# Second loop's attention: v times gate before the product, residual by a unit matrix, output copied once

## Chip, core and metric

One Trainium2 chip, one of its NeuronCores. The metric is the device time of one execution in microseconds (us). All arithmetic in the part that changes is float32.

## What is computed

Two layers run on x of 16 rows x 512 tokens x 256 features. Each layer normalizes, modulates, applies an attention-like mixer, and adds it through a gate; then it does the same with a second mixer. The change lies in the last step of the second layer: three tree-routed networks give q, k and v of each row, and softmax attention over them is gated and added to x. Cut to that:

```
def _L1_ffn_ref(x, ...):
    q = _fff(x, q_node_w, ...)
    k = _fff(x, k_node_w, ...)
    v = _fff(x, v_node_w, ...)
    scale = 1.0 / np.sqrt(LATENT).astype(np.float32)
    attn = jax.nn.softmax(jnp.einsum('bqd,bkd->bqk', q, k) * scale, axis=-1)
    return jnp.einsum('bqk,bkd->bqd', attn, v)
...
h = _layernorm(x, axis=-1) * (1 + cb) + sb
x = x + gb * _L1_ffn_ref(h, ...)
```

The gate gb has one value per row and feature, and is the same for all 512 tokens of a row.

## The kernel before

The program is written out engine by engine, with semaphores between them; no scheduler orders anything. It has three parts: a first loop over four rounds of four rows (all of layer 0, and layer 1 up to its second mixer, whose input x goes to memory), a middle part (routing of the tokens, and the three networks over sorted tiles of tokens, whose outputs also go to memory), and the second loop, which the change touches. All three networks' outputs are gathered back by token with indirect transfers.

The second loop has eight rounds (`ROUNDS_C`) of two rows (`NSC`, index `s`). A row has four of the eight PSUM banks, `bank_c(s, 0..3)`, each 128 partitions x 512 values. In SBUF, x lies feature-major as `[128, 2, 512]` (two halves of the features on the partitions, tokens along the line); q, k and v lie token-major as `[128, 4, 256]` (four tiles of 128 tokens). One round, with the lines of the kernel:

- POOL gathers q, k (L811, waits for the transposes of the round before) and v (waits for the v products of the round before). SP loads x for the next round (L677), once the last transposes of the present one are done (`o_tok`).
- TensorE turns q and k to feature-major, 16 transposes a row (L1851). ScalarE copies q out (L1089), VectorE copies k (L1481).
- TensorE makes the scores, four tiles of 128 tokens by 512 a row (L1859, recorded at the helper's line L1512). VectorE takes each tile's maximum (L1486) and scales it (L1490), ScalarE takes the exponential with the sum beside it (L1094).
- After all maxima VectorE takes reciprocals (L1495) and scales the probabilities (L1499).
- TensorE turns the probabilities, 16 transposes a row (L1866), ScalarE copies them out (L1099).
- TensorE multiplies with v (L1873, recorded at L1512). v is the stationary operand, the turned probabilities move, 512 columns at a time, so the result is feature-major, in banks 0 and 1 of the row.
- VectorE multiplies by the gate and adds x (L1505), one instruction for each half of the features, with the gate as a value per partition.
- TensorE turns the sum to token-major, 8 transposes a row (L1881), into banks 2 and 3. ScalarE copies those out (L1104) and issues the store (L1108).

Each engine takes its own instructions strictly in the order in which they are written, row 0 ahead of row 1 in each step. At the end of a round TensorE waits until ScalarE has copied the last output (L1884), so rounds do not overlap on TensorE. A semaphore's name in this loop is often an older one used on: `pv_done` (v products done) is `out1_done`, `p_held` (turned probabilities copied) is `solve_back`, `x4_done` (residual added) is `x3_done`, `o_tok` is `o_turned`, `c_loaded` (x loaded) is `b_loaded`, `c_mod` (the round's modulation copied, L1478) is `mod_held`.

A float32 product is recorded as two instructions on TensorE, a transpose as one.

Of the kernel before, what the change touches and what calls it, by code (L numbers as in the profile page):

```python
# [19 lines left out]
ALU = mybir.AluOpType  # L20
# [8 lines left out]
P = 128  # L29
B, T, D = 16, 512, 256  # L30
NS = 4
NSC = 2
ROUNDS, ROUNDS_C = B // NS, B // NSC
K2 = D // P
# [106 lines left out]
def build(nc, x_in, w_in, wout_in, wnode_in, w1_in, w2_in, wmod_in, cond_in, scal_in, mats_in, slim_in, tabs_in, route_in, path_in,  # L141
          x2_rows, x3_rows, xin, yout, out):
    with ExitStack() as ctx:
# [124 lines left out]
        def take_c(n):  # L268
            used[0] += n
            assert used[0] <= MEM, used[0]  # L270
            return mem_c[:, used[0] - n:used[0]]
# [56 lines left out]
        for s in range(NSC):  # L328
            r = Row()
            r.x = take_c(K2 * T).rearrange("p (k t) -> p k t", k=K2)  # L330
            r.tok = [take_c(K2 * T).rearrange("p (t d) -> p t d", t=TT) for _ in range(NETS)]
            r.vtok = r.tok[2]
            r.nets = [take_c(K2 * T).rearrange("p (k t) -> p k t", k=K2) for _ in range(2)]
            r.out = take_c(K2 * T).rearrange("p (t d) -> p t d", t=TT)
            r.small = take_c(4 * TT).rearrange("p (a t) -> p a t", a=4)
            rows_c.append(r)
        assert used[0] <= htok_at + TILES * D
# [24 lines left out]
        def bank_c(s, k):  # L362

            return ps[:, 4 * s + k]
# [217 lines left out]
        pv_done = out1_done.in_second_loop(NSC, 1)  # L582
        x4_done = x3_done.in_second_loop(NSC, 1)
        o_tok = o_turned.in_second_loop(NSC, 1)
        o_tok_held = out1_gated.in_second_loop(NSC, 1)
# [41 lines left out]
        def _(sp):  # L627
# [53 lines left out]
            for it in range(0, ROUNDS_C - 1):  # L681
                for s in range(NSC):
                    sp.wait_ge(o_tok.sem, o_tok.at(it, s))
                    load_last(it + 1, s)
# [150 lines left out]
        def _(act):  # L835
# [249 lines left out]
            with act.Fori(0, ROUNDS_C) as it:  # L1085
# [15 lines left out]
                for s in rows:  # L1101
                    act.wait_ge(o_tok.sem, o_tok.at(it, s))
                    act.wait_ge(c_stored[s].sem, it * 16 + 16)
                    nc.scalar.activation(rows_c[s].out.rearrange("p t d -> p (t d)").rearrange("p (b n) -> p b n", b=K2),  # L1104
                                         ps[:, 4 * s + 2:4 * s + 4], ACT.Copy).then_inc(o_tok_held.sem, 1)
                for s in rows:
# [7 lines left out]
        def _(dve):  # L1114
# [361 lines left out]
            with dve.Fori(0, ROUNDS_C) as it:  # L1476
                rows = range(NSC)
                nc.vector.tensor_copy(mod[:, 0:NSC, :], modpairs[:, it]).then_inc(c_mod.sem, 1)  # L1478
                for s in rows:
                    dve.wait_ge(qk_turned.sem, qk_turned.at(it, s))  # L1480
                    nc.vector.tensor_copy(rows_c[s].nets[1], ps[:, 4 * s + 2:4 * s + 4]).then_inc(k_held.sem, 1)  # L1481

                for t in range(TT):
# [3 lines left out]
                    for s in rows:  # L1487
                        dve.wait_ge(smax.sem, smax.at(it, s, t))
                        r = rows_c[s]
                        nc.vector.tensor_scalar(r.small[:, 1, t:t + 1], r.small[:, 0, t:t + 1], -QK_SCALE, None, ALU.mult).then_inc(smax_scaled.sem, 1)  # L1490
                for t in range(TT):
                    for s in rows:
# [3 lines left out]
                    for s in rows:  # L1496
                        dve.wait_ge(srecip.sem, srecip.at(it, s, t))
                        r = rows_c[s]
                        nc.vector.tensor_scalar(r.prob[:, t], r.prob[:, t], r.small[:, 3, t:t + 1], None, ALU.mult).then_inc(sprob.sem, 1)  # L1499
                dve.wait_ge(c_mod.sem, c_mod.at(it, 0))  # L1500
                for s in rows:
                    dve.wait_ge(c_loaded[s].sem, it * 16 + 16 * (ROUNDS + 1))
                    dve.wait_ge(pv_done.sem, pv_done.at(it, s))
                    for k in range(K2):
                        last = nc.vector.scalar_tensor_tensor(rows_c[s].x[:, k], bank_c(s, k), md(s, 1, GB, k), rows_c[s].x[:, k], ALU.mult, ALU.add)  # L1505
                    last.then_inc(x4_done.sem, 1)
                dve.wait_ge(x4_done.sem, x4_done.at(it, NSC - 1))

        @block.tensor
        def _(pe):  # L1510
# [333 lines left out]
            with pe.Fori(0, ROUNDS_C) as it:  # L1844
                rows = range(NSC)
                for s in rows:
                    pe.wait_ge(qk_in[s].sem, it * 16 * 2 * TT + 16 * 2 * TT)
                    for net in range(2):
# [19 lines left out]
                for s in rows:  # L1868
                    pe.wait_ge(v_in[s].sem, it * 16 * TT + 16 * TT)
                    pe.wait_ge(p_held.sem, p_held.at(it, s))  # L1870
                    for m in range(K2):
                        for kt in range(TT):
                            last = mm(bank_c(s, m), rows_c[s].vtok[:, kt, m * P:(m + 1) * P], rows_c[s].probT[:, kt], kt == 0, kt == TT - 1)  # L1873
                    last.then_inc(pv_done.sem, 1)

                for s in rows:
                    pe.wait_ge(x4_done.sem, x4_done.at(it, s))
                    for t in range(TT):
                        for k in range(K2):
                            at = t * D + k * P  # L1880
                            last = nc.tensor.transpose(bank_c(s, 2 + at // T)[:, at % T:at % T + P], rows_c[s].x[:, k, t * P:(t + 1) * P], mat("ident"))  # L1881
                    last.then_inc(o_tok.sem, 1)

# [108 lines left out]
```

## Time and profile before

| | us |
|---|---|
| median of 3 runs | 3399.28 |
| lowest, highest | 3397.07, 3404.95 |
| the profiled execution | 3399.26 |
| its span, first to last instruction | 3397.3 |
| TensorE busy in the span | 2615.7 (77%) |
| VectorE busy | 1927.9 (57%) |
| ScalarE busy | 1312.0 (39%) |
| POOL busy | 1282.9 (38%) |

The busy shares are means over all parts of the program; the second loop is its last 381 us. The profile names lines, tiles and engines: PE is TensorE (PEld its weight loads), DVE VectorE, ACT ScalarE, POOL GpSimd, SP the queue that issues loads. `mem_c` is the block of SBUF that all tiles of the second loop lie in, `ps` is PSUM, so rows are told apart by their lines. The chain of waits follows the work that ended last back to the start, at each step to what released it or to the instruction before it on its engine. "PEclk" is the clock that TensorE was granted, as a share of 2.4 GHz.

### The profile page before, as it was taken

How to read it: one execution, taken by the hardware profiler on the slowest of the kernel's cores; microseconds unless marked ns; L12 is line 12 of the kernel's file. 1: busy time of each engine (PE TensorE's matmuls, PEld its weight loads, DVE VectorE, ACT ScalarE, POOL GpSimd, SP SyncE). 2: the span in 40 equal slices, each digit the busy share in tenths (PEclk: the TensorE clock that was granted, in tenths of full speed). 3: DMA queues.
4: the chain of work that ended last, by engine and by line, in shares of the span. 5: the costliest groups of instructions: out<-in, count | busy, mean ns of one | idle time of the engine just before them, and what ended most of it. 6: DMA issues, size and time to landing. Idle time of an engine off the chain costs nothing.

```text
span 3397.3 us, 132643 instructions
## 1 busy us (share of the span) xinstructions
PE 2615.7 (77%) x57720; PEld 1843.7 (54%) x57721; DVE 1927.9 (57%) x4288; ACT 1312.0 (39%) x3099; POOL 1282.9 (38%) x1797
## 2 busy tenths in 40 slices
PE   5896678889658888965888895588780688888887
PEld 4443577544358754434874443487450577765454
DVE  2458965365895626589552668865560354543323
ACT  2346155334515543451544354154330233333332
POOL 0329233141814314181422427142126771035541
PEclk9998576899766699976669997677885788989999
DMA  8500000100000110000010000001303685633432
GB/s 301 184 25 1 3 1 25 50 1 25 1 3 1 37 39 1 25 1 3 1 50 26 1 25 2 2 1 50 138 25 158 234 275 193 208 124 117 122 111 63
DMA packets 148686, 225.48 MB, mean 66 GB/s; under 512 B 11441, under 2 KB 124401, under 8 KB 147953
## 3 DMA queue, kind: packets, MB, share of 16 engines
q1 hardware_dynamic: 72432, 96.82, 8.7%
q10 hardware_dynamic: 57600, 75.51, 6.2%
q0 software_dynamic: 18432, 50.36, 4.4%
q8 instruction: 121, 1.98, 0.2%
q14 instruction: 101, 0.82, 0.1%
HBM read 109.39 MB, written 113.25 MB: 66 GB/s over the span
## 4 chain that ended last, share of the span: by engine, by line
PE 62%; DVE 16%; issue 12%; POOL 6%; ACT 3%; DMA 1%; SPq 0%; ACTq 0%; DVEq 0%; POOLq 0%
PE ps L1512 57%; DVE mem L1290 3%; DVE mem L1293 2%; POOL xin_slots_q L805 2%; PE ps L1801 2%; POOL mem L740 1%; PE ps L1851 1%; PE ps L1866 1%; POOL mem L744 1%; DVE mem L1300 1%; DVE mem L1261 1%; DVE mem_c L1499 1%; DVE mem L1271 1%; DVE mem L1305 1%; PE ps L1577 1%
## 5 line engine op out<-in xcount | busy, mean ns | idle before, releaser
L1512 PE MATMUL ps<-mem 32*32 32x32 f32 (+4 forms) x50656 | 1352.9, 232 | 330.3 <-issue 105.7
L1512 PEld LDWEIGHTS ps<-mem 32*32 32x32 f32 (+1 forms) x50656 | 962.0, 140 | 713.6 <-issue 648.7
L1512 PE MATMUL ps<-mem_c 128*128 128x128 f32 (+4 forms) x2152 | 528.8, 388 | 84.1 <-issue 61.4
L1512 PE MATMUL ps<-mem,mats 128*32 128x128 f32 (+3 forms) x2240 | 400.7, 370 | 146.0 <-DVE mem L1239 75.1
L1512 PEld LDWEIGHTS ps<-mem_c 128*128 128x128 f32 (+2 forms) x2152 | 320.1, 204 | 206.1 <-issue 187.8
L1512 PEld LDWEIGHTS ps<-mem,mats 128*128 128x128 f32 (+1 forms) x2240 | 277.6, 178 | 271.3 <-DVE mem L1239 89.4
L778 POOL TENSOR_TENSOR mem<-mem,tabs 128x64 f32<-128x64 f32 x1024 | 268.4, 293 | 404.6 <-PE ps L1512 313.4
L959 ACT ACTIVATE mem<-mem,tabs 128x64 f32<-128x64 f32 x1024 | 292.0, 340 | 276.2 <-PE ps L1512 236.7
L1049 ACT ACTIVATE mem_c<-ps,mem_c 64x128 f32<-64x128 f32 x240 | 87.6, 365 | 314.8 <-PE ps L1512 240.9
L1462 DVE COPY mem_c<-ps 128x256 f32<-128x256 f32 x240 | 102.3, 426 | 174.5 <-PE ps L1512 174.4
L1801 PE MATMUL ps<-mats,mem_c 128*128 128x128 f32 x480 | 99.1, 292 | 94.0 <-DMA mem_c<-xin_slots_q 89.5
L731 POOL TENSOR_TENSOR mem<-mem 128x1024 f32<-128x1024 f32 x16 | 126.6, 7939 | 96.0 <-DVE mem L1217 96.0
L1217 DVE SCALAR_TENSOR_TENSOR mem<-mem,scal 128x512 f32<-128x512 f32 x192 | 127.6, 747 | 59.3 <-ACT mem L914 59.3
L1456 DVE COPY mem_c<-ps 128x256 f32<-128x256 f32 x240 | 100.4, 418 | 94.2 <-PE ps L1801 94.2
L714 POOL TENSOR_TENSOR mem<-mem,derived 128x512 f32<-128x512 f32 x64 | 87.3, 1400 | 169.6 <-ACT mem L860 169.6
L947 ACT ACTIVATE mem<-mem,tabs 128x128 f32<-128x128 f32 x128 | 41.3, 390 | 276.1 <-PE ps L1512 249.1
L811 POOL DMA_INDIRECT mem_c<-yout_slots_v,mem_c x64 | 61.0, 952 | 213.9 <-DMA yout_slots_v<-mem_c 104.9
L1801 PEld LDWEIGHTS ps<-mats,mem_c 128*128 128x128 f32 x480 | 73.1, 153 | 124.0 <-issue 100.5
L1174 DVE RECIPROCAL mem<-mem 128x256 f32<-128x256 f32 x16 | 26.4, 1710 | 164.7 <-ACT mem L875 164.7
L1357 DVE TENSOR_TENSOR mem<-mem,ps 128x64 f32<-128x64 f32 x256 | 56.7, 221 | 109.0 <-ACT mem L965 107.6
L1342 DVE TENSOR_TENSOR mem<-mem,tabs 128x64 f32<-128x64 f32 x512 | 118.1, 289 | 0.0
L740 POOL TENSOR_TENSOR mem<-mem 128x1024 f32<-128x1024 f32 x48 | 114.0, 2415 | 0.0
(166 smaller groups left out, 3626.6 us busy)
## 6 DMA issues: line engine op xcount, KB each, us to landing
x_rows<-mem ACTq DMA_DIRECT2D x32, 512.0 KB, 3.1
mem_c<-x_rows SPq DMA_DIRECT2D x32, 512.0 KB, 4.5
mem<-in_x ACTq DMA_DIRECT2D x20, 512.0 KB, 6.1
xin_slots_q<-mats SPq DMA_DIRECT2D x5, 2048.0 KB, 7.5
xin_slots_k<-mats SPq DMA_DIRECT2D x5, 2048.0 KB, 7.5
xin_slots_v<-mats SPq DMA_DIRECT2D x5, 2048.0 KB, 7.5
mem_c<-xin_slots_q SPq DMA_DIRECT2D x20, 512.0 KB, 5.7
yout_slots_q<-mem_c ACTq DMA_DIRECT2D x20, 512.0 KB, 5.8
```

Source lines behind the costliest of these rows:

```text
L731: nc.gpsimd.tensor_tensor(unit(s, SQK), unit(s, KF), unit(s, KF), ALU.mult).then_inc(k_squared.sem, 1)
L740: nc.gpsimd.tensor_tensor(unit(s, VF), unit(s, VF), unit(s, TAP_UNIT[j]), ALU.add).then_inc(v_added.sem, 1)
L778: last = nc.gpsimd.tensor_tensor(slot_of(s, kind), each_head(by_chunk(s, src)[:, :, c], K2), own([P, K2]), ALU.mult)
L959: last = nc.scalar.activation(slot(q, kind)[:, :, :, hh], chunk_of(q, src, c), ACT.Copy, scale=own_head[:, hh:hh + 1])
L1049: nc.scalar.activation(hid[i % 4][0:LEAF_W, :], up_slot(i)[0:LEAF_W], ACT.Relu, bias=w1_now[i % 4][0:LEAF_W, W1B:W1B + 1]).then_inc(hid_he ...
L1217: last = nc.vector.scalar_tensor_tensor(halves(s, dst)[:, k], padded_halves(s, u)[:, k, j:j + T], sc("conv", (m * K2 + k) * TAPS + j), hal ...
L1290: nc.vector.tensor_tensor(tmp, colj, rowj, ALU.mult).then_inc(solve_mul.sem, 1)
L1342: last = nc.vector.tensor_tensor(slot_of(s, "products"), each_head(by_chunk(s, QMASK)[:, :, c], K2), own([P, K2]), ALU.mult)
L1456: nc.vector.tensor_copy(ht[i % 4], turn_slot(i)).then_inc(t_held.sem, 1)
L1462: nc.vector.tensor_copy(ys[i // GT][:, i % GT, :], ps[:, 6 + i % 2, 0:D]).then_inc(y_held.sem, 1)
L1512: return nc.tensor.matmul(dst, lhsT, rhs, start=start, stop=stop)
L1801: last = nc.tensor.transpose(turn_slot(i)[:, k * P:(k + 1) * P], xs[i // GT % XG][:, i % GT, k * P:(k + 1) * P], mat("ident"))
```

## The change

The gate moves to the head of the attention: TensorE multiplies the gate's column, repeated to 128 columns, with the unit matrix, which gives a tile in which each partition holds all 256 gate values; VectorE copies it to SBUF (`gate`), and multiplies v by it. The v product has its operands exchanged: the turned probabilities are stationary, v moves 256 columns at a time, and the result is token-major. Ahead of the four products of a token tile, x is added into the same PSUM region by two products with the unit matrix, x being the stationary operand. So the sum is in PSUM, token-major, and ScalarE copies it out from banks 0 and 1. VectorE's two gate-and-residual instructions and TensorE's eight last transposes of each row are gone.

```
@@ second loop's events
-        x4_done = x3_done.in_second_loop(NSC, 1)
-        o_tok = o_turned.in_second_loop(NSC, 1)
+        gate_spread = x1_done.in_second_loop(NSC, 1)
+        gate_held = r_gate.in_second_loop(NSC, 1)
+        v_gated = v0_gated.in_second_loop(NSC, 1)
@@ SP
-                    sp.wait_ge(o_tok.sem, o_tok.at(it, s))
+                    sp.wait_ge(pv_done.sem, pv_done.at(it, s))
                     load_last(it + 1, s)
@@ ScalarE
-                    act.wait_ge(o_tok.sem, o_tok.at(it, s))
+                    act.wait_ge(pv_done.sem, pv_done.at(it, s))
                     act.wait_ge(c_stored[s].sem, it * 16 + 16)
                     nc.scalar.activation(rows_c[s].out.rearrange("p t d -> p (t d)").rearrange("p (b n) -> p b n", b=K2),
-                                         ps[:, 4 * s + 2:4 * s + 4], ACT.Copy).then_inc(o_tok_held.sem, 1)
+                                         ps[:, 4 * s:4 * s + 2], ACT.Copy).then_inc(o_tok_held.sem, 1)
@@ VectorE
                 nc.vector.tensor_copy(mod[:, 0:NSC, :], modpairs[:, it]).then_inc(c_mod.sem, 1)
                 for s in rows:
+                    dve.wait_ge(gate_spread.sem, gate_spread.at(it, s))
+                    nc.vector.tensor_copy(rows_c[s].gate, bank_c(s, 0)[:, 0:D]).then_inc(gate_held.sem, 1)
+                for s in rows:
                     dve.wait_ge(qk_turned.sem, qk_turned.at(it, s))
...
+                for s in rows:
+                    dve.wait_ge(gate_held.sem, gate_held.at(it, s))
+                    dve.wait_ge(v_in[s].sem, it * 16 * TT + 16 * TT)
+                    nc.vector.tensor_tensor(rows_c[s].vtok, rows_c[s].vtok, rows_c[s].gate.unsqueeze(1).broadcast_to([P, TT, D]), ALU.mult).then_inc(v_gated.sem, 1)
                 for t in range(TT):
...
-                dve.wait_ge(c_mod.sem, c_mod.at(it, 0))
-                for s in rows:
-                    dve.wait_ge(c_loaded[s].sem, it * 16 + 16 * (ROUNDS + 1))
-                    dve.wait_ge(pv_done.sem, pv_done.at(it, s))
-                    for k in range(K2):
-                        last = nc.vector.scalar_tensor_tensor(rows_c[s].x[:, k], bank_c(s, k), md(s, 1, GB, k), rows_c[s].x[:, k], ALU.mult, ALU.add)
-                    last.then_inc(x4_done.sem, 1)
-                dve.wait_ge(x4_done.sem, x4_done.at(it, NSC - 1))
@@ TensorE
                 for s in rows:
+                    pe.wait_ge(c_mod.sem, c_mod.at(it, 0))
+                    for k in range(K2):
+                        last = mm(bank_c(s, 0)[:, k * P:(k + 1) * P], md(s, 1, GB, k).broadcast_to([P, P]), mat("ident"))
+                    last.then_inc(gate_spread.sem, 1)
+                for s in rows:
+                    pe.wait_ge(gate_held.sem, gate_held.at(it, s))
                     pe.wait_ge(qk_in[s].sem, it * 16 * 2 * TT + 16 * 2 * TT)
...
                 for s in rows:
-                    pe.wait_ge(v_in[s].sem, it * 16 * TT + 16 * TT)
+                    pe.wait_ge(c_loaded[s].sem, it * 16 + 16 * (ROUNDS + 1))
+                    pe.wait_ge(v_gated.sem, v_gated.at(it, s))
                     pe.wait_ge(p_held.sem, p_held.at(it, s))
-                    for m in range(K2):
+                    for t in range(TT):
+                        tok = slice(t * P, (t + 1) * P)
+                        dst = bank_c(s, t // 2)[:, t % 2 * D:(t % 2 + 1) * D]
+                        for k in range(K2):
+                            mm(dst[:, k * P:(k + 1) * P], rows_c[s].x[:, k, tok], mat("ident"), k == 0, False)
                         for kt in range(TT):
-                            last = mm(bank_c(s, m), rows_c[s].vtok[:, kt, m * P:(m + 1) * P], rows_c[s].probT[:, kt], kt == 0, kt == TT - 1)
+                            last = mm(dst, rows_c[s].probT[:, kt, tok], rows_c[s].vtok[:, kt], False, kt == TT - 1)
                     last.then_inc(pv_done.sem, 1)
-
-                for s in rows:
-                    pe.wait_ge(x4_done.sem, x4_done.at(it, s))
-                    for t in range(TT):
-                        for k in range(K2):
-                            at = t * D + k * P
-                            last = nc.tensor.transpose(bank_c(s, 2 + at // T)[:, at % T:at % T + P], rows_c[s].x[:, k, t * P:(t + 1) * P], mat("ident"))
-                    last.then_inc(o_tok.sem, 1)
```

Where the instructions stand now is shown at three places. Names in brackets are the semaphores that a row waits for, under their first names: `solve_back` is `p_held`, `v0_gated` is `v_gated`, `x3_done` is `x4_done`, `r_gate` is `gate_held`, `mod_held` is `c_mod`, `v_sig` is the event of the exponential. Line numbers of the changed kernel are a few higher. A product counts once here.

TensorE at the head of a round, in the changed kernel:

```order
L1513 MATMUL ps<-mats,mod 128x128 [waits mod_held]
L1513 MATMUL ps<-mats,mod 128x128
L1513 MATMUL ps<-mats,mod 128x128 [waits mod_held]
L1513 MATMUL ps<-mats,mod 128x128
L1853 ISA
L1854 ISA [waits r_gate]
L1858 MATMUL ps<-mats,mem_c 128x128 [waits c_qk_in0]
```

Before, the row with the wait for `c_qk_in0` (L1851 there) was the first of a round; four products and a wait for VectorE's copy now stand ahead of it.

VectorE between the last scores and the scaling of the probabilities, in the changed kernel:

```order
L1491 TENSOR_REDUCE mem_c<-ps 128x1 [waits head_sum]
L1495 TENSOR_SCALAR mem_c<-mem_c 128x1 [waits head_norm] x2
L1498 ISA [waits r_gate]
L1499 TENSOR_TENSOR mem_c<-mem_c 128x1024 [waits c_v_in0]
L1499 TENSOR_TENSOR mem_c<-mem_c 128x1024 [waits c_v_in1,r_gate]
L1504 RECIPROCAL mem_c<-mem_c 128x1 [waits v_sig] x2
L1508 TENSOR_SCALAR mem_c<-mem_c 128x512 [waits head_rnorm] x2
```

Before, the reciprocals followed the scaled maxima at once; two multiplications of v now lie between them, and the residual (L1505 of the kernel before), which closed the round, has left VectorE's queue.

TensorE at the v products, first as it was, then as it is (one token tile of the first row; three more of the same pattern follow, then the second row):

```order
L1512 MATMUL ps<-mem_c 128x512 [waits solve_back,c_v_in0]
L1512 MATMUL ps<-mem_c 128x512 x7
L1512 MATMUL ps<-mem_c 128x512 [waits solve_back,c_v_in1]
L1512 MATMUL ps<-mem_c 128x512 x7
L1881 MATMUL ps<-mats,mem_c 128x128 [waits x3_done]
L1881 MATMUL ps<-mats,mem_c 128x128 x7
```

```order
L1876 REGISTER_ALU
L1513 MATMUL ps<-mats,mem_c 128x128 [waits solve_back,v0_gated,b_loaded0]
L1513 MATMUL ps<-mats,mem_c 128x128
L1513 MATMUL ps<-mem_c 128x256 x4
L1513 MATMUL ps<-mats,mem_c 128x128 x2
```

The eight transposes a row that waited for VectorE are gone; eight products with the unit matrix stand among the v products, behind the wait for the turned probabilities, and the v products are twice as many and half as wide.

## Rows read from the trace of the kernel before

**Rows 1.** Busy time by stretch, one round: PE, PEld, DVE, ACT, POOL, clock, DMA.

```profile
3202.87:3250.70 47.83, 40.44 (x144) 24.00 (x145) 15.84 (x39) 15.20 (x29) 23.39 (x25) 0.93 0.36 109
```

**Rows 2.** Chain of waits, one round: start, us, what (first column in us).

```profile
3202.35 0.52 issue
3202.87 5.37 PE ps L1851 x32
3208.24 13.75 PE ps L1512 x32
...
3222.01 0.69 DVE mem_c L1486
...
3226.65 3.58 PE ps L1866 x16
...
3230.25 2.08 ACT mem_c L1099 x4
...
3232.46 14.01 PE ps L1512 x32
...
3246.56 1.42 DVE mem_c L1505 x2
...
3248.03 1.11 PE ps L1881 x8
...
3249.16 1.03 ACT mem_c L1104
```

**Rows 3.** Timeline of TensorE, 3198 to 3250 us: start, us, what, idle before.

```profile
3198.45 1.03 PE L1881 MATMUL ps<-mats,mem_c 128*128 128x128 f32 x8
...
3226.65 5.38 PE L1866 MATMUL ps<-mats,mem_c 128*128 128x128 f32 x32 [4.68 <-DVE mem_c L1499]
3232.46 13.99 PE L1512 MATMUL ps<-mem_c 128*128 128x512 f32 x32 [0.43 <-ACT mem_c L1099]
...
3248.03 1.09 PE L1881 MATMUL ps<-mats,mem_c 128*128 128x128 f32 x8 [0.70 <-DVE mem_c L1505]
```

**Rows 4.** Timeline of TensorE, routing part, 2396 to 2412 us.

```profile
2403.29 3.84 PE L1512 MATMUL ps<-mem_c,mats 128*128 128x128 f32 x32 [0.58 <-DVE mem_c L1399]
```

**Rows 5.** Groups by line and form, whole span: busy, mean ns of one.

```profile
L1462 DVE COPY mem_c<-ps 128x256 f32<-128x256 f32 x240 | 102.3, 426 | 174.5 <-PE ps L1512 174.4
...
L1382 DVE TENSOR_TENSOR mem<-mem 128x1024 f32<-128x1024 f32 x16 | 19.6, 1226 | 40.9 <-ACT mem L1003 40.9
...
L1881 PE MATMUL ps<-mats,mem_c 128*128 128x128 f32 x128 | 17.0, 276 | 5.6 <-DVE mem_c L1505 5.6
...
L1881 PEld LDWEIGHTS ps<-mats,mem_c 128*128 128x128 f32 x128 | 14.4, 141 | 11.7 <-DVE mem_c L1505 7.5 <-issue 4.2
```

**Rows 6.** Timeline of ScalarE, 3222 to 3226 us.

```profile
3224.05 0.20 ACT L1094 ACTIVATION_READ_ACCUMULATOR mem_c<-ps,mem_c 128x1 f32 x1
```

**Rows 7.** DMA issues of the span (median us to landing), and POOL's timeline.

```profile
mem_c<-yout_slots_v,mem_c POOLq DMA_INDIRECT x64, 2.8
...
3028.48 0.95 POOL L811 DMA_INDIRECT mem_c<-yout_slots_v,mem_c  x1 [0.30 <-issue]
```

**Rows 8.** Busy time by stretch, first loop, 256-wide products.

```profile
600.00:609.00 9.00, 9.00 (x43) 7.92 (x43) 4.46 (x7) 0.00 (x0) 0.00 (x0) 1.00 0.61 198
```

**Rows 9.** Busy time by stretch, second loop, clock in the third column from the right.

```profile
3226.65:3230.15 3.50, 3.50 (x17) 3.50 (x18) 0.34 (x1) 0.00 (x0) 0.46 (x1) 0.52 0.18 60
3230.30:3232.20 1.90, 1.73 (x16) 1.49 (x14) 0.00 (x0) 1.90 (x5) 0.00 (x0) 1.00 0.00 0
...
3202.90:3206.25 3.35, 3.35 (x16) 3.35 (x17) 0.00 (x0) 1.28 (x1) 0.73 (x1) 0.50 0.96 282
```

**Rows 10.** Chain of waits, other rounds' heads, and TensorE's timeline at the fourth.

```profile
3016.19 3.71 PE ps L1851 x32
...
3062.49 5.38 PE ps L1851 x32
...
3156.71 3.71 PE L1851 MATMUL ps<-mats,mem_c 128*128 128x128 f32 x32 [1.63 <-ACT mem_c L1104]
```

More of the change, by code:

```diff
@@ L335, in build @@
             r.small = take_c(4 * TT).rearrange("p (a t) -> p a t", a=4)
+            r.gate = take_c(D)
             rows_c.append(r)
```

## The prediction

> **What bounds the kernel now.** I read the chain of waits first, then TensorE's timeline, then the stretches cut by stage, and last the groups of instructions that stand in for the new work. The second loop has eight rounds, 3016 to 3394 us, and one round lasts 47.83 us with TensorE busy for 40.44 [rows 1]. The chain of one round shows a single thread with no overlap worth speaking of [rows 2]. Turning q and k takes 5.37, the scores 13.75, then VectorE works alone from the last score until it has scaled the last probabilities of the first row (3222.01 to 3226.6, 4.6 us). Turning the first row's probabilities takes 3.58, ScalarE's copy 2.08, the products with v 14.01. Behind them come VectorE's gate and residual (1.42), the last eight transposes (1.11), ScalarE's copy out (1.03) and the loop's turn (0.52). Whatever the change puts on this thread costs its full length, eight times. The turns and copies of the other row lie beside it: the first row's last transposes run from 3198.45 for 1.03, before VectorE has ended the second row's residual [rows 2, 3].
>
> Times below are against the profiled execution, 3399.26 us (span 3397.3), which is the median of the three runs (3399.28) to 0.02 us.
>
> **What is removed.** From the end of the v products (3246.47) to the start of ScalarE's copy (3249.16) lie 2.69 us: handovers, two gate instructions, eight transposes of the second row [rows 2]. Afterwards ScalarE takes PSUM straight from TensorE, a handover of 0.03 as between the transposes and the copy now. Gain: 2.66 us a round. The copy itself stays at 1.03 for the same 1024 elements a partition.
>
> **What is added at the head of the round.** TensorE spreads the gate (two 128x128 products a row), VectorE copies 128x256 out of PSUM, and only then may the first transposes start, as the order shows. The nearest row is a run of 128-wide products with constants as weights: 32 records, two to a product, in 3.84 us [rows 4]. The last one's own length is about 0.276, by the transposes of the same width [rows 5], so they follow each other by (3.84 - 0.276) / 31 = 0.115. Four records: 3 x 0.115 + 0.276 = 0.62. VectorE's copy of this shape takes 0.426 [rows 5]. Two handovers of 0.09 and 0.05 (3246.47 to 3246.56, and 3247.98 to 3248.03) and two more waits on TensorE's queue make it 1.3. The second row's pair and its copy lie beside the first row's copy and transposes. The weights are one column repeated 128 times, which no row shows; I take the row with ordinary weights. Bounds: 0.89 without any drain or handover (4 x 0.115 + 0.426), 1.7 if all of it runs at half clock.
>
> **What is added between scores and probabilities.** VectorE multiplies v by the gate, 1024 elements a partition for each row. A product of this shape with all operands in SBUF takes 1.226 [rows 5]; two make 2.4. They stand in VectorE's queue behind the last scaled maximum and ahead of the first reciprocal, the very stretch in which VectorE alone holds the thread. Nothing hides them: the last exponentials end at 3224.25 while VectorE still scales until 3226.6 [rows 2, 6]. v is there: in the first round its last gather is issued at 3028.48 and lands 2.8 later [rows 7], while the multiply comes at 3016.19 + 1.3 + 3.71 + 13.75 + 0.9, about 3036 [rows 2, 10]; later rounds have more room. Queued behind it are the reciprocals, the scaling and through them the transposes. Bounds: 2.3 to 2.5.
>
> **What is added to the v products.** Each row gets eight products with the unit matrix, sixteen records, behind the wait for the transposed probabilities, so both rows' lie on the thread: 32 x 0.115 = 3.7 us [rows 4]. Bounds: 1.9 if such a product cost one record, as a transpose does (eight in 1.11 [rows 2], 0.12 apart); 6.7 at half clock (16 records in 3.35 [rows 9]). I take 3.7, the same shape in the same engine. The v products turn from 512 to 256 columns and from 32 to 64 records a round. Products 256 wide, each with weights of its own, went by at full clock 43 records (two of them cut by the window) in 9.00 us, 0.209 to 0.220 apiece [rows 8]: 64 of them take 13.4 to 14.1, against 14.01 now. I count 0.
>
> Two transfers move. The load of x waits for the v products, not for the transposes behind them, and is wanted at the next round's v products instead of its residual: earlier at one end, a few us earlier at the other, with most of a round between. The gathers of v wait for the same event as before and start at most 1.8 us later for the first row. SP's and POOL's queues have nothing late behind them. The copy of the modulation moves to VectorE's idle time, so the gate products find it ready.
>
> **Sum.** A round: -2.66 + 1.3 + 2.4 + 3.7 = +4.74, eight rounds +37.9.
>
> **The clock.** The turning of q and k ran at half clock (0.50 granted, 1.2 GHz) for most of its length in five of eight rounds (two of them shown), about 5.37 against 3.71 us where the granted clock stayed at 1.00 (2.4 GHz) [rows 2, 9, 10]. What stood ahead was the same each time but in the first: idle 0.70, 1.1 us of transposes, idle 1.6 [rows 3, 10]. After the change only the copy and the loop's turn leave TensorE idle (1.7), then about a microsecond of gate products with a gap of some 0.3. That is less idle time than in rounds that kept the clock: I take full clock in all eight rounds, -5 x 1.66 = -8.3. The turning of the probabilities starts at half clock now, after 4.68 us of idle [rows 3, 9]; with 7 us it will do so too, and I count no change. Forecast: 3399.26 + 37.9 - 8.3 = 3428.9, so 3429.
>
> The Trainium skill, "TensorE: Matmul & The Clock Gate" (Part 4: PE-mode transpose), says that full clock does not engage for transposes, as they do not count as busy in the same way. By that rule the turning of q and k would stay slow in every round, and the sum would be that of the first rival. The trace disagrees: nothing but transposes ran when the clock rose from 0.52 to 1.00 near 3230.2, and 32 of them went through in 3.71 us at 3156.71 [rows 9, 10].
>
> **The rivals.**
> *The clock falls at the head of every round.* For it: it did in five of eight. Then the three good rounds lose 1.66 each, nothing comes back from the five, and the gate products take 0.4 longer: 37.9 + 5.0 + 3.2 = 46.1, 3445. Chance 0.12.
> *The clock holds at both turnings.* The first row's part of the probabilities' turning takes 15 x 0.12 + 0.276 = 2.1 in place of 3.58, 8 x 1.5 = 12 less: 3417. Against it: the idle time ahead grows from 4.7 to 7. Chance 0.06.
> *Weight loads become visible.* The v products would load weights 64 times a round, 32 more than before. If a load could not run beside the product ahead of it, 32 x 0.14 (a transpose's load [rows 5]) = 4.5 a round, 36 in all: 3465. The 256-wide row is against it: 7.92 us of loads lay inside 9.00 us of products [rows 8]. Chance 0.03. A rule that speaks so stands in the same page of the Trainium skill (Part 3, The mechanism): loads overlap with running products only where the row group differs. Here every load takes all 128 rows, and the trace shows the overlap all the same.
> *Not slower: the unit-matrix products run in idle time.* Place: TensorE waits for ScalarE's copy of the probabilities, and the products, which need only x and PSUM, fill that wait. If all 3.7 vanished, 29.6 us would go: 3399. It decides from 22.8 us hidden on (2.85 a round), where the rest falls to 0.2% (6.8 us, about what a measurement of this kernel can tell from no change). Against it: the wait for the copy stands ahead of these products in the queue, and TensorE is idle there for 0.43 only [rows 3]. Chance 0.03.
>
> **The numbers.** The forecast has 0.74, the rivals 0.24, and 0.02 is left for something I do not see. Low end 3414: the clock holding twice (3417), or the unit products at a transpose's price (-14.4). High end 3442: the forecast with the gate block at its bound (+3.2), the multiply (+0.8), the v products (+0.7) and 1 us a round if a longer slow stretch follows the longer idle time (+8). Left out: 3445, 3465, 3399 and the unseen, 0.20 together. Faster by over 0.2%: 0.02, from the unseen. Within: 0.03. Slower: 0.95.
>
> **What would show it.** In the changed profile a round should last about 51 us. The chain should go from the v products straight to ScalarE's copy; two multiplies of 1.2 should stand between the last scaled maximum and the first reciprocal; the stretch of unit and v products should last 17.7 in place of 14.0; the gate products and one copy should stand ahead of the transposes with about 1.3, and those should take 3.7 in all rounds. The prediction is wrong if the v stretch stays near 14, if VectorE's multiplies lie beside the scores, or if the rounds stay at 48 or less on average.

## The result, and the profile after

| | before | changed |
|---|---|---|
| median, us (4 runs of each) | 3398.18 | 3431.15 |
| lowest, highest | 3394.93, 3404.95 | 3426.32, 3435.17 |
| profiled execution | 3399.26 | 3431.57 |
| second loop in it | 377.3 | 407.4 |

The changed kernel is slower: ratio 1.0094, 95% interval 1.0073 to 1.0114. The profiled executions differ by 32.3 us. Of these 2.2 lie ahead of the second loop, where both kernels have the same work: TensorE's first instruction of the loop starts at 3016.19 before [rows 10] and at 3018.43 after. This start lies anywhere between 3009.2 and 3021.6 in the fourteen kernels profiled for this study. The last row of the table leaves it out: from that first instruction (transposes of q, or gate products) to the end of ScalarE's last copy out. The loop became 30.1 us longer.

The chain of waits through one round of the changed kernel (start, us, what; the counterpart of [rows 2]):

```profile
3220.76 1.03 ACT mem_c L1106
3221.79 0.49 issue
3222.28 0.72 PE ps L1513 x4
...
3223.02 0.44 DVE mem_c L1483
3223.46 0.14 issue
3223.60 3.71 PE ps L1858 x32
3227.31 13.75 PE ps L1513 x32
...
3243.07 1.22 DVE mem_c L1499
...
3247.59 0.47 DVE mem_c L1508
3248.06 0.04 issue
3248.11 6.06 PE ps L1873 x32
3254.17 17.50 PE ps L1513 x96
3271.67 0.02 issue
3271.69 1.03 ACT mem_c L1106
3272.73 0.49 issue
```

Read it beside the old chain. Behind the v products stand 0.02 us and ScalarE's copy; the residual and the last transposes have left the thread. The stretch with v has become 96 records long. Ahead of the transposes of q and k (L1858) stand the gate products and VectorE's copy (L1483), 3222.28 to 3223.60. The second multiplication of v (L1499, 1.22) stands in full between the maxima and the scaled probabilities; the first one lies in the piece ahead of it called "issue" (time for which the profile shows no wait), which is about as long. One thing is new: the turning of the probabilities (L1873) is in the chain with all its 32 transposes, and ScalarE's copy behind the first 16 isn't. The turning as a whole ended after ScalarE had copied the first row's part.

Busy time by stretch: the round, the turning of q and k, the first half of the probabilities' turning (the clock is the third column from the right; compare [rows 1, 9]):

```profile
3222.28:3273.21 50.93, 42.14 (x200) 31.88 (x201) 16.17 (x39) 15.30 (x29) 23.61 (x25) 0.93 0.34 104
3223.60:3227.30 3.70, 3.70 (x33) 3.70 (x34) 1.52 (x2) 1.36 (x2) 2.79 (x4) 1.00 1.03 368
3248.11:3251.60 3.49, 3.49 (x17) 3.49 (x18) 0.43 (x2) 0.00 (x0) 0.00 (x0) 0.50 0.00 0
```

TensorE's timeline at the first round and the fifth (start, us, what, idle before; compare [rows 3, 10]):

```profile
3018.43 1.15 PE L1513 MATMUL ps<-mats,mod 128*128 128x128 f32 x8 [0.69 <-DVE mod L1480]
...
3044.35 5.55 PE L1873 MATMUL ps<-mats,mem_c 128*128 128x128 f32 x32 [7.15 <-DVE mem_c L1508]
3050.28 0.68 PE L1513 MATMUL ps<-mats,mem_c 128*128 128x128 f32 x4 [0.37 <-ACT mem_c L1101]
3050.80 1.89 PE L1513 MATMUL ps<-mem_c 128*128 128x256 f32 x8
...
3223.60 3.71 PE L1858 MATMUL ps<-mats,mem_c 128*128 128x128 f32 x32 [0.17 <-DVE mem_c L1483]
...
3248.11 6.06 PE L1873 MATMUL ps<-mats,mem_c 128*128 128x128 f32 x32 [7.06 <-DVE mem_c L1508]
```

The transposes of q and k take 3.71 in all eight rounds. The probabilities' turning takes 5.55, 5.67, 5.80, 5.94, 6.06, 6.19, 6.30 and 6.46. From the starts in the timelines of TensorE and ScalarE the two loops can be laid side by side, all eight rounds together:

| stretch of the thread | before | after | change | forecast |
|---|---|---|---|---|
| start of the work with v to ScalarE's last copy | 133.5 | 141.1 | +7.6 | +8.3 |
| that copy to the transposes of q | 11.0 | 21.3 | +10.3 | +10.4 |
| turning of q and k | 37.8 | 29.7 | -8.1 | -8.3 |
| scores and VectorE up to the probabilities' turning | 147.1 | 166.3 | +19.2 | +19.2 |
| that turning up to the work with v | 46.9 | 48.1 | +1.1 | 0 |
| sum | 376.3 | 406.4 | +30.1 | +29.6 |

(The sums lack the last copy, 1.0.) Two theories of the clock could explain the third line, and this table shows neither: less idle time at the head, as the prediction says, or the moment at which the head comes. The runs below take the terms apart, and then these two.

### The profile page after: what moved, and what is told of

Its sections match the earlier page's. It is cut to its first block, busy times and chain, and to the rows that moved or that the text cites. A ratio compares the mean times of both kernels' runs of the same rounds, so it can differ in the third digit from the quotient of the medians.

```text
span 3429.6 us, 133539 instructions
## 1 busy us (share of the span) xinstructions
PE 2636.1 (77%) x58168; PEld 1915.0 (56%) x58169; DVE 1929.6 (56%) x4288; ACT 1312.1 (38%) x3099; POOL 1287.2 (38%) x1797
## 4 chain that ended last, share of the span: by engine, by line
PE 62%; DVE 16%; issue 12%; POOL 6%; ACT 3%; DMA 1%; ACTq 1%; SPq 0%; DVEq 0%; POOLq 0%
PE ps L1513 58%; DVE mem L1292 3%; DVE mem L1295 2%; POOL xin_slots_q L807 2%; PE ps L1802 2%; PE ps L1873 1%; POOL mem L742 1%; POOL mem L746 1%; DVE mem L1302 1%; PE ps L1858 1%; DVE mem_c L1508 1%; DVE mem L1263 1%; DVE mem L1273 1%; DVE mem L1307 1%; POOL mem L733 1%
## 5 line engine op out<-in xcount | busy, mean ns | idle before, releaser
L1513 PE MATMUL ps<-mem_c 128*128 128x128 f32 (+5 forms) x2408 | 536.2, 363 | 81.0 <-issue 60.9
L1513 PEld LDWEIGHTS ps<-mem_c 128*128 128x128 f32 (+2 forms) x2408 | 362.8, 201 | 153.9 <-issue 125.3
```

Source lines behind the costliest of these rows:

```text
L1513: return nc.tensor.matmul(dst, lhsT, rhs, start=start, stop=stop)
```

## The experiments

Each kernel was timed against the kernel before on the same chip (its medians there: 3398.4 for e1 to e8, 3396.8 for e9 to e12). Loop lengths are those of the profiled execution, worked out as above.

| run | median, us | ratio to before, 95% interval | loop, us |
|---|---|---|---|
| changed kernel | 3431.15 | 1.0094 (1.0073 to 1.0114) | 407.4 |
| e1 v times gate among the scores | 3408.33 | 1.0026 (1.0013 to 1.0040) | 386.5 |
| e2 no unit products | 3398.11 | 1.0004 (0.9993 to 1.0014) | 379.3 |
| e3 gate spread a round ahead | 3418.85 | 1.0057 (1.0043 to 1.0071) | 399.0 |
| e5 e1 and e3 together | 3403.07 | 1.0016 (1.0004 to 1.0027) | 379.7 |
| e4 before, v products halved | 3399.78 | 1.0001 (0.9988 to 1.0013) | 380.0 |
| e9 before, 1.72 us longer round | 3403.78 | 1.0018 (1.0007 to 1.0030) | 381.3 |
| e10 gate between the rows' v products | 3430.58 | 1.0102 (1.0083 to 1.0120) | 406.8 |
| e8 before, unread products at the head | 3391.00 | 0.9974 (0.9962 to 0.9987) | 368.8 |
| e7 before, unread products in the gap | 3380.06 | 0.9941 (0.9921 to 0.9961) | 356.1 |
| e6 e5, unread products in the gap | 3390.93 | 0.9975 (0.9962 to 0.9987) | 365.2 |
| e11 changed, unread products in the gap | 3421.28 | 1.0067 (1.0048 to 1.0086) | 395.1 |
| e12 before, unread products at both | 3376.82 | 0.9939 (0.9921 to 0.9957) | 356.0 |

### What each part of the change costs

**e1.** VectorE's multiplications go to where it waits for scores:

```diff
-                for s in rows:
-                    dve.wait_ge(gate_held.sem, gate_held.at(it, s))
...
+                    if t in (1, 2):
+                        s = t - 1
+                        dve.wait_ge(gate_held.sem, gate_held.at(it, s))
```

> The changed kernel with one thing moved: VectorE multiplies v by the gate among the scores (first row after the second tile's maxima, second row after the third's) and no longer between the last maximum and the first reciprocal. Theory (the multiply lies on the one thread of the round): the stretch in which TensorE waits between the last scores and the turning of the probabilities falls from 7.06 to 4.7 us, 8 x 2.4 = 19 us come back, 3431 becomes 3412 (1.004 of the kernel before). Rival (VectorE is the bound in the scores as well, so the multiply only moves): the scores stretch from 13.75 to about 16 and the time stays at 3431.

VectorE's timeline of e1, while TensorE makes the scores:

```profile
3225.12 0.69 DVE L1491 TENSOR_REDUCE mem_c<-ps 128x1 f32<-128x512 f32 x1 [0.76 <-PE ps L1514]
3225.73 0.27 DVE L1495 TENSOR_SCALAR mem_c<-mem_c 128x1 f32<-128x1 f32 x2
3225.93 1.23 DVE L1500 TENSOR_TENSOR mem_c<-mem_c 128x1024 f32<-128x1024 f32 x1
3227.07 0.69 DVE L1491 TENSOR_REDUCE mem_c<-ps 128x1 f32<-128x512 f32 x1
3228.56 0.69 DVE L1491 TENSOR_REDUCE mem_c<-ps 128x1 f32<-128x512 f32 x1 [0.80 <-PE ps L1514]
```

The multiplication takes its 1.23 there too, but in time in which VectorE waited for TensorE: the waits of 0.76 and 0.80 around it are left over, and the last maximum follows the last score as before. The loop is 20.9 us shorter than in the changed kernel, 19.7 of it in this stretch. The term of 2.4 a round was place, not work.

**e2.** The products with the unit matrix go, and so x is missing from the output:

```diff
-                        for k in range(K2):
-                            mm(dst[:, k * P:(k + 1) * P], rows_c[s].x[:, k, tok], mat("ident"), k == 0, False)
```

> The changed kernel without the products with the unit matrix: the residual x is left out of the output. Theory (32 records of 0.112 us on the thread): the stretch of v products falls from 17.64 to 14.0 us a round, 8 x 3.6 = 29 us, time 3402 (1.001). Rival (the 256-wide products with twice the weight loads make the stretch long, the unit products run beside them): the stretch stays above 16 and the time above 3418.

The chain of e2, at the same step as above:

```profile
3232.69 6.20 PE ps L1873 x32
3238.89 13.83 PE ps L1513 x64
```

The work with v falls from 17.50 to 13.83 and the loop by 28.1 us, 3.5 a round. None of the unit products was hidden. Without them the loop is back at 379.3, 2.0 above the kernel before: what the change took off the thread, with the heads at full clock, nearly paid for the gate's two additions, and the unit products made the loss.

**e3.** The next round's gate is spread behind the present one's v products, into a third bank, and copied while ScalarE copies the output:

```diff
+            spread_gate(0)
             with pe.Fori(0, ROUNDS_C) as it:
...
+                spread_gate(it + 1)
                 pe.wait_ge(o_tok_held.sem, o_tok_held.at(it, NSC - 1))
```

> The changed kernel with the gate of the next round spread at the end of a round, into a third bank, while ScalarE copies the output; the head of a round has no product, no copy and no wait for it. Theory (the block costs 1.3 us a round): 8 x 1.3 = 10.5 us come back, 3420 (1.0065); the turning of q and k stays at 3.71 us in all rounds, as TensorE still works in the time ahead of it. Rival (the work at the head is what keeps the clock up): the turning of q and k falls to half clock and takes 5.37 in most rounds, 1.66 x 5 to 8 are lost, and the time is 3428 to 3434.

The chain of e3 at the end of a round:

```profile
3190.28 18.49 PE ps L1520 x104
3208.77 0.02 issue
3208.80 0.44 DVE mem_c L1483
3209.23 0.32 issue
```

VectorE's copy of the gate still ends the chain, since ScalarE's copy of the output now lies beside the gate products. From copy to transposes 1.65 in place of 2.85; the loop is 8.4 us shorter, of 10.3 that the block had cost. All eight heads stay at 3.71, as expected.

**e5.** Both moves together.

> The changed kernel with both moves at once: v gated among the scores and the gate of the next round spread at the end of a round. What is left of the added work on the thread is the unit-matrix products (3.6 us a round), what is taken off is 2.66, and the clock holds at the head. Theory (the terms add): 3431 less the 22 us of the first move and 12 of the second, 3397 (1.000 of the kernel before, 0.998 to 1.002). Rival (the two moves share a wait and give only the larger): 3408.

The expectation was some 6 us too good. It added differences of medians; the loops say -20.9 and -8.4 alone, 29.3, and -27.7 together. What is missing of the sum is in the probabilities' turning, which grew from 5.05 in the first round to 6.66 in the last, as in the changed kernel. The rest can only lie outside the loop.

**e4.** The kernel before, with each 512-wide v product cut into two of 256 and weights loaded for each:

> The kernel before with one thing changed: each v product of 512 columns is two of 256, so weights are loaded twice as often, as in the changed kernel, and nothing else differs. Theory (a load hides beside the product ahead of it): v products stay at 14.0 us a round, time 3398, ratio 1.000. Rival (loads become visible, 32 more of 0.14 us a round): the stretch is 18.5, and the time 3434 (1.0105).

The chain of e4 (its heads are at half clock in seven of eight rounds, one of them shown):

```profile
3202.67 5.21 PE ps L1851 x32
...
3232.13 14.07 PE ps L1512 x64
```

64 records take 14.07 where 32 took 14.01 [rows 2]; of the loop's 2.7 more, 2.4 are its heads, 40.2 in all where the kernel before has 37.8. The Trainium skill, "TensorE: Matmul & The Clock Gate" (Part 3, The mechanism), says in its list of what overlaps that weight loads do so with running products only where the row group differs; the paragraph ahead of that list also lets a load for the background weight buffer go ahead. All these loads take the whole height of the array. By the first rule 32 more of them would show; the measurement, 0.06 a round, decides against it here and fits the second.

### Why the head of the round ran at full clock

**e10.** The changed kernel, the next round's gate spread between the first and the second row's work with v, and VectorE's copy there:

```diff
+                    if s:
+                        spread_gate(it + 1)
```

> The changed kernel, with the next round's gate spread between the first and the second row's products with v, and copied by VectorE there, so the head holds no gate products: only the copy out, the loop's turn and then the transposes, one idle piece of about 1.6 us. The gate products (about 0.5) stay on the thread, copy and handovers leave it. If the clock holds at the head because less idle time stands ahead of it than before, the eight turnings of q and k stay at 3.71: 3431.2 - 8 x (1.3 - 0.5) = 3425 (0.9981). If it was the gate work at the head that held it, five to eight of them go to 5.37: 3433 to 3438 (1.0006 to 1.0020).

TensorE's timeline of e10 at a head that has no gate work:

```profile
3213.52 3.71 PE L1868 MATMUL ps<-mats,mem_c 128*128 128x128 f32 x32 [1.68 <-ACT mem_c L1106]
```

All eight heads take 3.71, seven of them without gate work ahead, so it was not the gate work that held the clock. The time is another matter: no gain came (1.0102 against 1.0094, the intervals overlap; the loop is 0.6 shorter). From copy to transposes 1.2 us a round went, but the work with v grew by 0.9, because both rows' gate products, eight records, now stand on the thread, and some 0.7 us of the loop went again between the scores and the end of the probabilities' turning. I had counted 0.5 a round for the gate products, as if only four did.

**e9.** The kernel before, with two 512-wide products that nobody reads behind the wait for the first row's copied probabilities:

```diff
                     pe.wait_ge(p_held.sem, p_held.at(it, s))
+                    if s == 0:
+                        for _ in range(2):
+                            mm(bank_c(0, 2), rows_c[0].nets[0][:, 0, 0:P], rows_c[0].nets[1][:, 0])
```

> The kernel before, with two 512-wide products that nobody reads (1.72 us) behind the wait for the first row's copied probabilities: 13.7 us more work on the thread, the head of the round and what stands ahead of it untouched. If it is the idle time ahead that decides the clock of q's and k's turning, five of eight rounds stay at 5.37: 3398.2 + 13.7 = 3412 (1.0040). If what decides is where in time the head falls, the longer round may put all eight at 3.71: 3412 - 5 x 1.66 = 3404 (1.0016); or all eight at 5.37: 3412 + 3 x 1.66 = 3417 (1.0055).

TensorE's timeline of e9, end of the first round and head of the second:

```profile
3066.47 1.09 PE L1884 MATMUL ps<-mats,mem_c 128*128 128x128 f32 x8 [0.70 <-DVE mem_c L1505]
3069.16 3.71 PE L1851 MATMUL ps<-mats,mem_c 128*128 128x128 f32 x32 [1.60 <-ACT mem_c L1104]
```

This run decides against the prediction's reason. The idle time at the head is what it was, 0.70, eight transposes, 1.60 [rows 3, 10], and yet all eight heads take 3.71 where five took 5.27 to 5.38. The loop grew by 4.0 in place of 13.7: the eight heads returned 8.1, the probabilities' turning 1.6. The prediction's reason, less idle time ahead, is not what decides between the two levels here. The same instructions with the same gaps ran at either level, as the round's length differed.

The profiled executions also show when the granted clock fell. Three pairs of stretches of 0.1 us, each on both sides of a fall: at a slow head of the kernel before, then ahead of the probabilities' turning in the fifth and the sixth round of the changed kernel:

```profile
3202.81:3202.91 0.10, 0.04 (x1) 0.05 (x1) 0.00 (x0) 0.00 (x0) 0.10 (x1) 1.00 0.87 328
3202.91:3203.01 0.10, 0.10 (x1) 0.10 (x2) 0.00 (x0) 0.00 (x0) 0.10 (x1) 0.53 0.89 369
...
3246.04:3246.14 0.10, 0.00 (x0) 0.00 (x0) 0.10 (x2) 0.00 (x0) 0.10 (x1) 0.99 1.14 246
3246.14:3246.24 0.10, 0.00 (x0) 0.00 (x0) 0.10 (x1) 0.00 (x0) 0.10 (x1) 0.50 0.23 82
...
3297.24:3297.34 0.10, 0.00 (x0) 0.00 (x0) 0.10 (x2) 0.00 (x0) 0.10 (x1) 0.99 0.50 205
3297.34:3297.44 0.10, 0.00 (x0) 0.00 (x0) 0.10 (x3) 0.00 (x0) 0.10 (x1) 0.50 0.51 205
```

In the first six rounds of the changed kernel these falls come 51.20 us apart, while the turnings begin 50.94 apart. Each turning so begins 0.26 us earlier against its fall, and 0.26 us more at half clock cost it about 0.13: it grew by 0.11 to 0.16 a round, while the idle time ahead of it did not (7.15 in the first round, 7.06 in the fifth). The Trainium skill, "TensorE: Matmul & The Clock Gate" (Part 1, What's actually happening), says that the chip watches TensorE's activity on a rhythm of its own, which a kernel's start doesn't reset. The trace agrees: the falls kept their spacing, and the round moved against it.

The heads follow the same rhythm. Within each trace all falls and rises of the second loop lie whole steps of one length apart, to 0.002 us, so one can count from them when a step came near a head at which the clock did not change. In the kernel before, e4, e7 and e9 the heads of the second to eighth rounds all have the old gaps ahead of them. Twelve of these 28 were slow; in them a step came between 0.33 us ahead of the head's start and 0.47 behind it, and the clock fell there. In the other sixteen the nearest steps came 0.74 or more ahead and 0.85 or more behind, and the clock stayed at 1.00. So with the old gaps it is the moment that decides. In the changed kernel a step came 0.74 to 2.14 ahead of these heads, at moments at which the old gaps kept full clock as well. This was read from the traces afterwards; e9 is the only run that was made for the moment.

**e8.** The kernel before, with one unread 256-wide product while TensorE waits for the second row's residual and one 512-wide while the output is copied:

> The kernel before with two unread products at the end of a round: one of 256 columns while TensorE waits for the second row's residual, one of 512 while ScalarE copies the output. Theory (the head of the round is slow because TensorE stood idle for most of the stretch ahead of it, so the change got 8.3 us back by standing idle less): the turning of q and k takes 3.7 in all eight rounds, 5 x 1.66 = 8 us come back, 3390 (0.9976). Rival (which rounds are slow does not depend on the work ahead): 5.37 stays in five of eight rounds, 3398.

All eight heads take 3.71 and the loop is 8.5 shorter. By itself this looks like proof that the idle time had been the cause; beside e9 it isn't, since there the idle time stayed. The traces suggest that idle time counts all the same where the moment is bad: five heads of e3, e8, e10 and e11 with a step 0.06 to 0.23 ahead of them stayed at 3.71 with less idle time ahead, where the old gaps lost the clock.

### What the probabilities' turning loses, and a faster kernel

**e7.** The kernel before, with five unread products while TensorE waits for the first scaled probabilities:

```diff
+                pe.wait_ge(sexp.sem, sexp.at(it, 0, 0))
+                for _ in range(5):
+                    mm(bank_c(0, 0), rows_c[0].nets[0][:, 0, 0:P], rows_c[0].nets[1][:, 0])
```

> The kernel before with the same five unread products while TensorE waits for the scaled probabilities. Theory: the turning of the probabilities goes at full clock, the part of it on the thread falls from 3.58 to about 2.0, 8 x 1.6 = 12 us, 3398 becomes 3386 (0.9965), less if the head of the round falls to half clock in more rounds than five. Rival (no effect of the idle time on the clock): 3398.

TensorE's timeline of e7, one round, and under it the clock of its two turnings:

```profile
3132.08 3.71 PE L1869 MATMUL ps<-mats,mem_c 128*128 128x128 f32 x32 [0.39 <-DVE mem_c L1499]
...
3154.53 3.71 PE L1851 MATMUL ps<-mats,mem_c 128*128 128x128 f32 x32 [1.58 <-ACT mem_c L1104]
```

```profile
3154.53:3158.20 3.67, 3.67 (x33) 3.67 (x34) 1.23 (x1) 2.31 (x2) 1.87 (x3) 1.00 0.99 276
3131.90:3135.50 3.60, 3.42 (x31) 3.42 (x32) 0.52 (x2) 1.42 (x3) 0.64 (x1) 1.00 0.27 73
```

Both turnings take 3.71 in all eight rounds. From the start of the probabilities' turning to the work with v now 4.2 us pass, where it was 5.4 to 6.5: 13.2 in all, and the heads give another 8.1 without having been touched. 21.3 together, and the loop is 21.2 shorter. I had expected the first part only. The heads' part need not come from the unread products, which end 22 us ahead of them: the round also got shorter, and a step came 1.01 to 2.56 ahead of every head, where e9 and the kernel before kept the clock as well.

**e12.** Both sets of unread products.

> The kernel before, with unread products at both places: five 512-wide ones while TensorE waits for the first scaled probabilities, and one 256-wide and one 512-wide around the end of the round. If the two gains were of different turnings they would add: 3398.2 - 18 - 7 = 3373 (0.9926). As the first place alone had already put all sixteen turnings of q, k and the probabilities at 3.71, nothing is left for the second: 3380 (0.9947), at most a few us above it if the product at the end delays the next round.

The loop is 356.0, as in e7: nothing was left for the second set to gain. In three of its heads a step came between 0.01 ahead and 0.40 behind, and they kept full clock; e7 met no such moment in the profiled execution. As far as the medians tell, e7 is the kernel to keep, at 0.9941 (0.9921 to 0.9961) of the kernel before and so faster than both.

**e6.** e5 with the products of e7.

> As the kernel with both moves, and TensorE makes five products of 512 columns, whose results nobody reads, while it would wait for the scaled probabilities (first bank of the first row, free once its exponential is taken). Theory (the slow turning of the probabilities comes from the idle time ahead of it): the turning takes 3.7 in place of 5.4 to 6.5 in every round, about 2 us a round on the thread, 3397 becomes 3381 (0.995). Rival (the clock falls for another reason, or the extra products delay the turning by more than they save): 3397 or above.

Both turnings take 3.71 in all rounds; the loop falls by 14.5 against e5. The median is 10 us above what I expected, 6 of which e5 had handed on. With both of the gate's additions moved and both turnings at full clock, the changed order of work (365.2) still stands 9.1 above e7 (356.1). Most of that, 7.8, lies between the start of the work with v and ScalarE's copy (17.66 a round against 16.69): the unit products cost more than the residual and the transposes that went.

**e11.** The changed kernel with seven unread products in its longer gap.

> The changed kernel, with seven 512-wide products that nobody reads (6 us) while TensorE waits for the first scaled probabilities. If that wait is what puts the turning of the probabilities at half clock, it falls from 5.55 to 6.46 (mean 6.02) to 3.71 in all rounds; ScalarE's copy of the first row then ends the chain of that stretch, 2.0 + 2.1 behind the scaling as in the two earlier runs with such products, so about 2.0 a round comes back: 3431.2 - 16 = 3415 (0.9953). If the unread products delay the thread or the clock doesn't answer to them, 3431 or above.

TensorE's timeline of e11: two probabilities' turnings, and the one head of eight that ran at half clock, with the gate products ahead of it:

```profile
3243.73 3.71 PE L1876 MATMUL ps<-mats,mem_c 128*128 128x128 f32 x32 [1.05 <-DVE mem_c L1508]
...
3267.17 1.15 PE L1513 MATMUL ps<-mats,mod 128*128 128x128 f32 x8 [1.60 <-ACT mem_c L1106]
3268.50 5.37 PE L1858 MATMUL ps<-mats,mem_c 128*128 128x128 f32 x32 [0.17 <-DVE mem_c L1483]
...
3294.66 3.71 PE L1876 MATMUL ps<-mats,mem_c 128*128 128x128 f32 x32 [1.05 <-DVE mem_c L1508]
```

The turning answers as expected, 3.71 in all rounds; 1.8 us a round came back and 1.66 went again at one head, 12.3 in the loop. The ratio moved from 1.0094 to 1.0067, some 9 us in place of 16. That head is a second witness on the clock: idle 1.60, gate products, idle 0.17, the same as in the changed kernel's heads, and it ran at half clock. The fall came 0.23 behind its start.

## Why the prediction held, and the step that didn't

- **The bound.** A round is one thread, and what was put on it cost its length: the five stretches add up to the loop's 30.1 us, against 29.6 forecast.
- **Removed, 2.66.** From the end of the v products to ScalarE's copy 0.02 is left. Together with the unit products the stretch grew by 0.95 a round, forecast 1.04.
- **The gate at the head, 1.3.** 3222.28 to 3223.60 is 1.32. The four records on the thread took 0.72, forecast 0.62, the copy 0.44. If repeating one column as weights costs anything, it is within that 0.1.
- **v times gate, 2.4.** The stretch from the scores to the probabilities' turning grew by 2.4 a round. e1 shows that the multiplications lay where VectorE held the thread alone.
- **Unit products, 3.7.** From the start of the work with v to ScalarE's copy 17.66 pass in this round and 14.02 in e2's, so they cost 3.6. The rival that hid them in idle time is out.
- **Narrower v products, 0.** e4: 0.06 a round. The rival of visible weight loads is out.
- **The head's clock, -8.3.** The size was right, -8.1; **the reason failed**. The prediction argued that full clock would come in all eight rounds because less idle time stands ahead. e9 and e7 have it in all eight with the old idle time, e11 loses it once with the new one. What the traces show in its place is the moment: no step of the clock's rhythm came within 0.7 us of a head in the changed kernel. The prediction did not count on that, so this term came out right by luck, and without it the forecast would have been 3437. The rival, the clock falling at every head, did not come, but the argument that gave it only 0.12 was not what kept it away. The rule of the Trainium skill that the prediction weighed, "TensorE: Matmul & The Clock Gate" (Part 4, PE-mode transpose: full clock doesn't engage for transposes), would have left the heads slow: all eight took 3.71, at a granted clock of 1.00 in the round shown, with nothing but transposes in them.
- **The probabilities' turning, no change.** On the thread it is 1.1 us in eight rounds, so the term was near; but the row is longer than before, 5.55 to 6.46, and in the late rounds TensorE's own end takes the place of ScalarE's copy in the chain. That drift was not foreseen. e7 and e11 show that 13 us were to be had in this stretch before the change and 14 after it.

Still open is what makes the clock fall at one step and not at another. With the old gaps the moment sorts all 28 heads, and at such a moment five heads with less idle time kept full clock while that of e11 lost it; where the border lies with the new gaps no run shows. The traces are one execution of each kernel.

## What to carry to other kernels

An operation that is moved to save another is worth what the thread loses and gains, not what the engines do: the same multiplication of v costs 2.4 us a round behind the last maximum and almost nothing among the scores. Before work on a short stretch of transposes is traded for other products, look at its granted clock: here a few products that nobody reads, put where TensorE only waits, brought 18 us of the program, more than any order of the real work, though 8 of the loop's 21 came with the heads and may be owed to the round's new length. And where a stretch flips between two clock levels from round to round, count both levels into the range, compare the moments of the falls with the rounds, and test a reason with a run that changes the round's length alone.

## What the runs showed of the hardware

- 32 transposes took 3.71 or about 5.4 with the same instructions and the same gaps ahead of them (e9 beside the kernel before; e11 within one run). With one set of gaps, the moment against the clock's own rhythm told the two apart in 28 of 28 heads.
- Unread products in one waiting time raised the granted clock of the transposes behind it from 0.52 at first [rows 9] to 1.00 throughout (e7, at 3132.08). The head of the next round, 22 us later, was at 1.00 too (at 3154.53), but that these products did it is not shown.
- A float32 product with 256 moving columns and weights of its own cost half of one with 512: 64 in 14.07, 32 in 14.01.
